# Eight residual slots in place of seven, and half the scratch for the software DMA queues, in a fused attention and feed-forward layer

### What is the reference?

```python
# x: (4, 4096, 2048) f32
x = x + attn(_layernorm(x), Wq, bq, Wk, bk, Wv, bv)   # 16 heads of 128, 4 KV groups, causal
x = x + ffn(_layernorm(x), W_g, W_u, W_d)             # hidden 8192
def ffn(x, W_g, W_u, W_d):
    xq = activation_quant(rms_norm(x))     # rounded to 127 steps of the row's largest value
    g = silu(xq @ sign(W_g).T)
    u = xq @ sign(W_u).T
    return (g * u) @ sign(W_d).T
```

### Which lines change?

The residual slots become eight. Slot s holds slice s modulo 8, so slot and bank now have the same number, and the eighth slot takes 2,048 more bytes of each partition. Every semaphore count follows `NSL`. In the second group the slots 0 and 1, which share their memory with the two gate tiles `g_sb`, now come first in the loading order. The scratch that GpSimd's software DMA queues use for their descriptors shrinks from 8192 to 4096 bytes.

```diff
-NSL = 7
+NSL = 8

-    nc = bass.Bass("TRN2", target_bir_lowering=False, dynamic_dma_scratch_size=8192)
+    nc = bass.Bass("TRN2", target_bir_lowering=False, dynamic_dma_scratch_size=4096)
```

### What did one profiled run look like?

One profiled execution on the slowest core, in us unless ns is written; L12 is line 12 of the kernel. 1 busy time (PEld: TensorE's weight loads), 2 busy tenths in 40 slices (PEclk: granted clock), 3 DMA queues, 4 the chain that ended last, 5 costly groups with the idle time before them and its releaser, 6 DMA issues.

```text
span 3762.0 us, 58015 instructions; the slowest of 8 cores (3742.0 to 3762.0 us)
## 1 busy us (share of the span) xinstructions
PE 3675.9 (98%) x24128; PEld 1984.9 (53%) x24128; DVE 681.7 (18%) x1152; ACT 1486.6 (40%) x1187; POOL 82.8 (2%) x205
## 2 busy tenths in 40 slices
PE   6999999999999999999999999999999999999999
PEld 4778877777654444444444444444444444444444
DVE  4655543332220000000000000000000000000000
ACT  3333567777853333333332222233333333322221
POOL 0000000000000000000000000000000000000000
PEclk9999999999999999999999999999999999999999
DMA  9761211111344444444455566644444444456653
GB/s 225 211 186 70 102 69 69 55 49 46 109 150 156 147 155 157 148 154 151 151 186 198 173 190 190 184 151 154 149 157 154 149 156 147 155 167 180 190 185 109
DMA packets 95487, 553.78 MB, mean 147 GB/s; under 512 B 11008, under 2 KB 15104, under 8 KB 37888
## 3 DMA queue, kind: packets, MB, share of 16 engines
q1 hardware_dynamic: 74368, 503.92, 39.1%
q0 software_dynamic: 11648, 29.37, 4.2%
q10 hardware_dynamic: 9216, 16.78, 1.7%
HBM read 512.28 MB, written 50.33 MB: 150 GB/s over the span
## 4 chain that ended last, share of the span: by engine, by line
PE 92%; DMA 4%; DVE 2%; issue 1%; ACT 1%; POOL 0%; DVEq 0%; ACTq 0%; POOLq 0%
PE u_ps L783 23%; PE g_ps L783 23%; PE d_ps L802 22%; PE o_ps L731 6%; PE s L713 6%; PE qb L688 5%; PE kvp L645 3%; PE kvp L636 3%; DMA x1s<-x_scr 2%; DMA Wkv<-wkv_in 1%; DVE xr L457 1%; DMA out<-x1s 1%; PE xtr L616 1%; ACT etb L584 0%; PE qb L701 0%
## 5 line engine op out<-in xcount | busy, mean ns | idle before, releaser
L559 ACT ACTIVATE sg<-stg 128x2048 bf16<-128x2048 f32 x384 | 731.5, 1907 | 1174.8 <-PE d_ps L802 557.2
L802 PE MATMUL d_ps<-sg,pT 128*128 128x512 bf16 x4096 | 894.5, 382 | 22.1 <-DVE x1s L529 22.1
L783 PE MATMUL u_ps<-xqT,sg 128*128 128x512 bf16 x4096 | 905.0, 379 | 0.0
L783 PE MATMUL g_ps<-xqT,sg 128*128 128x512 bf16 x4096 | 905.0, 379 | 0.0
L802 PEld LDWEIGHTS d_ps<-sg,pT 128*128 128x128 bf16 x4096 | 402.2, 98 | 514.2 <-issue 37.2
L783 PEld LDWEIGHTS u_ps<-xqT,sg 128*128 128x128 bf16 x4096 | 400.3, 98 | 483.8
L783 PEld LDWEIGHTS g_ps<-xqT,sg 128*128 128x128 bf16 x4096 | 400.3, 98 | 483.2
L584 ACT ACTIVATE etb<-s 128x1024 bf16<-128x1024 f32 x544 | 533.4, 1021 | 220.5 <-PE s L713 219.1
L524 DVE TENSOR_TENSOR pT<-u_ps,g_sb 128x1024 bf16<-128x1024 f32 x128 | 156.8, 1225 | 1589.0 <-PE u_ps L783 1589.0
L598 ACT ACTIVATE g_sb<-g_ps 128x1024 bf16<-128x1024 f32 x128 | 131.0, 1023 | 636.3 <-PE g_ps L783 636.3
L731 PE MATMUL o_ps<-Vt,etb 128*128 128x129 bf16 x4352 | 345.0, 220 | 14.6 <-DVE xr L457 12.2
(11 more groups left out here) (45 smaller groups left out, 767.8 us busy)
## 6 DMA issues: line engine op xcount, KB each, us to landing
stg<-w_g SPq DMA_DIRECT2D x128, 1024.0 KB, 5.7
stg<-w_u SPq DMA_DIRECT2D x128, 1024.0 KB, 5.7
stg<-w_d SPq DMA_DIRECT2D x128, 1024.0 KB, 5.7
xst<-x_tiles SPq DMA_DIRECT2D x32, 1024.0 KB, 8.4
xr<-x_tiles SPq DMA_DIRECT2D x16, 1024.0 KB, 4.8
x_scr<-xr SPq DMA_DIRECT2D x16, 1024.0 KB, 4.0
x1s<-x_scr POOLq DMA_DIRECT2D x64, 256.0 KB, 8.0
out<-x1s ACTq DMA_DIRECT2D x64, 256.0 KB, 8.7
```

The source lines that it names most:

```text
L559: s.activation(sg[n % NSG][:], stg[n % NSTG][:], AF.Sign).then_inc(sg_ok, 1)
L783: i = te.matmul(ps[:, 512 * hf:512 * hf + 512].rearrange("p (t n) -> p t n", t=4), w[:, 128 * c:128 * c + 128], xqT3[:, 4 * hf:4 * hf + 4, ...
L802: i = te.matmul(dps[t][:], pT[:, TOK * hc + 128 * t:TOK * hc + 128 * t + 128], w[:, 512 * cc:512 * cc + 512], start=(it == 0 and cc == 0), ...
```

### How long did it take before?

| | |
|---|---|
| time, median of 3 runs | 3969.11 us (3768.47 to 4296.73) |
| profiled execution, its own time | 3763.6 us |
| its span, slowest core (core 6) | 3762.0 us |
| spans of the eight cores | 3742.0 to 3762.0 us |
| granted TensorE clock, mean of a core | 0.995 to 0.998 |
| PE busy | 3675.9 us (98%) |
| ACT busy | 1486.6 us (40%) |
| DVE busy | 681.7 us (18%) |
| POOL busy | 82.8 us (2%) |
| HBM traffic | 150 GB/s over the span |

### Faster or slower?

New time over old: 0.9924, so faster.

The changed kernel takes 3733.28 us (median of 20 runs, 3730.77 us the lowest) against 3775.31 us before (20 runs, 3751.73 us the lowest). The ratio is 0.9924, 95% interval 0.9898 to 0.995: 0.76% faster. The profiled execution took 3732.76 us, with a span of 3731.2 us on core 3; before it was 3763.6 us and 3762.0 us on core 6.

What follows compares the result with a forecast made beforehand. TensorE was taken to bound the down projection, delayed by late eighth additions. Terms of 22.1 + 10 + 2.9 = 35 us off 3763.6 gave 3729 us; the forecast was 3731 us, range 3714 to 3764 us.

Steps and rivals of the forecast that it cites:

- What bounded the kernel there: Down projection: TensorE bounds it; each quarter's eighth addition needs a slot load issued only after the quarter's first slice is stored.
- The first term: Down projection, quarter ends: TensorE's six waits for the last bank, 22.1 us in all, go away.
- The second term: Down projection, matmuls after TensorE's waits: six slow restarts at about 1.6 us each, 10 us in all, go away.
- The third term: End of the span: the last addition's wait of 2.85 us, counted as 2.9 us, is on the path and goes away.
- The caution that not all of it would show: Whole kernel: the 35 us may show only partly, as slowest cores set the time, waits differ and timed runs spread.
- The step on the scratch: GpSimd's projection weight loads at the start: the smaller scratch adds nothing to the 35 us in the likely case.
- the strongest way to the other side: Projection weights: GpSimd's first eight issues held back, four transfers losing 10 us each, 40 us on top, 3769 us.
- ScalarE's earlier return to its weights: Down projection: ScalarE returning earlier to its weights gains nothing, since TensorE never waited for it there.

### Why was the prediction right?

**What bounded the kernel there: right.** The prediction said that the eighth addition of each quarter waits for a slot that must first be stored and loaded again, and that TensorE, which wants the bank back, waits for part of that. That is the main cause of the measured gain. With eight slots and the dependency put back by one wait on GpSimd's queue, the kernel took 3769.41 us (one execution), where the changed kernel takes 3733.28 us (median) and 3732.76 us in its profiled execution; the wait of TensorE for the additions came back with it, 26.2 us on the slowest core, from none. With the dependency back in the second group of token blocks only, it took 3753.41 and 3755.43 us, roughly half of the loss.

**The first term, TensorE's waits, 22.1 us: right.** They are gone on all eight cores.

**The second term, the slow restart, 10 us: right in sum, with unequal parts.** The stretch from the first to the last down matmul shrank from 1800.2 to 1767.9 us on the slowest cores, 32.3 us. Of these 22.1 us were waits, and 10.2 us are left; by the pages, the busy time of the down matmuls fell by 10.1 us, from 894.5 to 884.4 us. The trace of before shows matmuls at half rate behind a wait. Its slowest core, in three stretches around one quarter's end (length, busy time and matmuls of TensorE, granted clock, DMA share, GB/s):

```profile
3300.00:3396.00 96.00, 96.00 (x446) 1.00 0.50 164
3400.00:3420.00 20.00, 15.18 (x66) 0.90 0.90 182
3417.00:3422.00 5.00, 4.60 (x11) 0.50 0.96 225
```

The granted clock has the two levels 1.2 and 2.4 GHz; 1.00 is the upper one and 0.50, behind the wait of 4.83 us that ended at 3417.40 us, the lower one. Weight loads there start 0.43 us apart instead of 0.216 us. The Trainium skill, in TensorE: Matmul & The Clock Gate, "Wait — 56ns, not 53.3ns?", gives 426.7 ns from start to start for 512 columns at the lower level and 215.7 ns at the upper one; the trace agrees with both.

The prediction took six restarts at about 1.6 us each. On this core five of them cost 1.5 to 2.6 us and the sixth nothing, 9.2 us in all, each read from the length of the unbroken stretch of matmuls behind the wait, against 110.67 us for 512 of them with no wait ahead. Two stretches of 484 matmuls show the difference, the first slow at its start and the second not:

```profile
2305.66 106.31 PE L802 MATMUL d_ps<-sg,pT 128*128 128x512 bf16 x484 [3.47 <-DVE x1s L529]
...
3649.73 104.62 PE L802 MATMUL d_ps<-sg,pT 128*128 128x512 bf16 x484 [2.65 <-DVE x1s L529]
```

That such parts add up to the 10 us of the prediction is in part luck. The remaining 1 us is, by an estimate, the run-out of the last matmul ahead of each of the six waits: a matmul lasts 379 ns and the next one of an unbroken row starts after 216 ns. The cores that waited least paid almost nothing of this term: with seven slots and the small scratch, one core whose six waits were at most 1.6 us each had 4.4 us of waits, and its stretch from the first to the last down matmul was 1773.2 us, only 0.9 us more than 1767.9 + 4.4. The slowest core of that execution had 25.0 us of waits and lost another 11.3 us.

**The third term, the last addition's wait, 2.9 us: right in kind, a little large.** The time from the last start of a matmul to the end of the span was 8.0 us before and is 6.1 us now, so 1.9 us were gained.

**The caution that not all of it would show: needed.** The sum on the slowest core of before gave 3729 us, the forecast was 3731 us, and the profiled execution took 3732.76 us. The slowest core of after reached its down projection 3.4 us later than that of before; such differences between cores and executions stay, while the waits that differed from core to core are gone. So the spans of the cores now lie within 6.6 us of each other, and lay within 20.0 us before.

**The step on the scratch: right, and the strongest way to the other side did not happen.** The prediction feared that GpSimd would be held ahead of its weight loads and that TensorE, already waiting for them, would pay in full. GpSimd is indeed held, once, for 6 us. With the small scratch and seven slots the kernel kept its time, ratio 1.0002 with interval 0.9974 to 1.003; with eight slots and 2048 bytes it took 3729.23 to 3732.45 us. What failed in that rival is the idea that a held issue is a late landing. On the slowest cores the last transfer of the K weights was issued at 6.9 us before, at 12.9 us with 4096 bytes and at 39.4 us with 2048 bytes, and it landed at 54.8, 52.8 and 53.1 us: behind the transfers already queued, the time of its issue did not set the time of its landing.

**ScalarE's earlier return to its weights, off the path: right.** ScalarE's wait for the additions fell from 106.2 to 45.2 us and nothing follows from it; TensorE waited for no signed weight in the feed-forward part in either kernel.

A miss lies in an experiment. With six slots and the scratch of before the kernel took 3784.65 us, where 3800 to 3820 us was expected. The second reload of a quarter was taken to cost the full distance between two store landings seen at one quarter end (7.4 us) each time; its addition came 5.1 us behind the first one's at the first quarter end, and 1.5 us behind it at the last.

### What carries over to other kernels?

When a stage frees as many banks at once as it fills, give it as many staging slots as banks: one slot less puts a store and a load in series between the last matmul and the next, every time round. Read such a cost as the wait plus the slow matmuls behind it (here 22.1 and 10.2 us), and read it per core, since the program's time is that of the core with the longest waits. Memory for the slot can come from a descriptor scratch when the trace shows that the software queue keeps enough transfers in flight with less; here three were enough.

### What did the runs show of the hardware?

- The scratch size sets how many software transfers GpSimd can issue ahead. For these 512 KB transfers (512 source rows of 2 KB, cast on the way) it issued all 8 without a stop at 8192 bytes, 7 at 4096 and 3 at 2048. It was then held (5.99 us, and 9.49 us on the cores shown) until the first one had landed: that was at 12.6 us with 4096 bytes and at 13.2 us with 2048 bytes, and the next issue started at 12.92 and 13.49 us. The Trainium skill, in DMA: Bandwidth & Descriptors, "The descriptor swizzle" and "Terms", has one completion descriptor per engine and side for a transfer, and 16 bytes per descriptor. By these, with one descriptor for each source row, an estimate is 33 descriptors per engine and side for one of these transfers, and 256 or 128 places in a ring of 4096 or 2048 bytes, so 7 and 3 transfers, as the traces show. That the scratch size is the size of each such ring is inferred from this agreement; at 8192 bytes the same estimate gives 15, more than the 8 that were issued, so the runs do not test it there.
- Not every wait of TensorE was followed by slow matmuls. On the core with six waits of at most 1.6 us none was (longest `d_ps` matmul 379 ns). On the slowest core of before the five waits of 2.81 to 4.83 us were (longest 635 ns), and the one of 2.65 us was not. What decides it was not tried.
- The landings of the first two stores of a quarter, whose additions are 0.86 us apart, come 1.3 to 8.2 us apart, as far as the reloads that wait for them show: on the slowest core of before, the second reload was issued 8.2 us behind the first at one quarter's end and 2.8 us behind it at another, and 1.3 us behind it at the end of the span with six slots. What holds the second store was not tried.
